# A pairwise-product recommender tower on one core: b tile dropped, the last y-x tile split, relu folded into the sum

### What does this kernel compute?

```python
def _cin_layer(h, h0, W, b):
    Hn, Mn = h.shape[1], h0.shape[1]
    Wr = W.reshape(W.shape[0], Hn, Mn)
    x = jnp.einsum('bhd,bmd,ohm->bod', h, h0, Wr) + b[None, :, None]
    return jax.nn.relu(x)

e = jnp.stack([tbl_f[ids[:, f]] for f in range(32)], axis=1)     # (1024, 32, 64)
x1 = _cin_layer(e, e, W1, b1)                                     # 128 outputs
x2 = _cin_layer(x1[:, :64], e, W2, b2)                            # 128 outputs
z = jnp.sum(jnp.concatenate([x1[:, 64:], x2], axis=1), axis=-1)
h = jnp.concatenate([z, dense_ctx], axis=1)
h = jnp.maximum(h @ W_top1 + b_top1, 0.0)
h = jnp.maximum(h @ W_top2 + b_top2, 0.0)
y = h @ W_top3
```

### What was edited?

The b tile is gone: of the first layer's four product tiles, one is y tile 0 times its own copy turned by 16 partitions within the 128 (a DMA makes it), and three are y tiles 2, 1 and 3 times y tile 0, read from a copy in SBUF. ScalarE squares 32 rows of y tile 0 three times for the extra pairs. The tile of y tile 0 times copy 0 becomes a seventh group, W, that is rounded by ScalarE like the others and whose rest VectorE makes. The relu of the second result is part of VectorE's sum, as a maximum with the negated bias. The orders of TensorE, VectorE, ScalarE and GpSimd differ, and so does the order of SyncE's queue. Tables of field order and weights change to match.

```diff
+L1_WITH = (None, 2, 1, 3)
...
+GROUP_YX = (((1, 2, 3), (0,)), ((1, 2, 3), (1,)), ((1,), (2, 3)), ((2,), (2, 3)), ((3,), (2, 3)), ((0,), (1, 2, 3)),
+            ((0,), (0,)))
+A, B, X, Y, Z, E, W = range(7)
...
-BY_POOL = (B, X, Y, Z)
+BY_ENGINE = (B, X, Y, Z, W)
...
+            def turn_y(c):
+                sp.wait_ge(s_ysame, c + 1)
+                sp.dma_start(yrot[0:P - TURN, :], ysame[TURN:P, :]).then_inc(s_yrot, 16)
+                sp.dma_start(yrot[P - TURN:P, :], ysame[0:TURN, :]).then_inc(s_yrot, 16)
+
...
+            turn_y(0)
+            for t in range(TILES):
                 for g in range(PER_TILE):
-                    rotate(t * PER_TILE + g, g % 2)
-                    if g == MOVE_AT:
+                    c = t * PER_TILE + g
+                    rotate(c, g % 2)
+                    if live(c + 1):
+                        turn_y(c + 1)
+                    if g == MOVE_AT and t < TILES - 1:
                         move(t + 1)
...
+                rest_by_pool(c, X)
                 if now and later and g == MOVE_AT:
                     pool.wait_ge(s_emb, (t + 1) * 16)
-                rest_by_pool(c, X)
+                rest_by_pool(c, Z)
+                rest_by_pool(c, Y)
+                rest_by_dma(c, E)
                 if now and (g < MOVE_AT or later):
                     before = sum(SHARES[MOVE_AT:g]) if g >= MOVE_AT else FIRST_SHARE + sum(SHARES[:g])
                     for f in range(before, before + SHARES[g]):
                         gather(f)
-                rest_by_pool(c, Y)
-                rest_by_dma(c, E)
-                rest_by_pool(c, Z)
...
-            if live(c - 2):
-                use_rest(c - 2, Z, last=True)
             if live(c - 1):
-                use_round(c - 1, X)
+                use_round(c - 1, Y)
+                use_round(c - 1, W)
             if live(c + 1):
                 chunk = (g + 1) % PER_TILE
                 if chunk % (PER_TILE // QUARTERS) == 0:
@@ -459,30 +464,26 @@
                                                parts[:, chunk * DD + dd, :, :].rearrange("p k f -> p (k f)"), identb[:, :])
                 done.then_inc(s_tp, 1)
             if live(c - 1):
-                use_round(c - 1, Y)
-                use_rest(c - 1, A)
+                use_round(c - 1, X)
+                use_rest(c - 1, X)
             if live(c + 1):
                 pe.wait_ge(s_stack, c + 2)
-                nc.tensor.matmul(misc[:, :], sel[:, YS, :], stack[:, 1 - parity, :],
-                                 start=True, stop=True).then_inc(s_bgen, 1)
                 if live(c - 1):
-                    pe.wait_ge(s_whole, c)
+                    pe.wait_ge(s_product[E], c)
                 make_y(1, 0)
             if live(c - 1):
+                use_rest(c - 1, A)
                 use_round(c - 1, E)
                 use_round(c - 1, B)
+                dense_step()
+                use_round(c - 1, Z)
+                use_rest(c - 1, B)
+                use_rest(c - 1, Z)
+                dense_step()
             if live(c):
                 if past(c - 1):
                     pe.wait_ge(s_z2, c - 1)
                 use_round(c, A, first=True)
-            if live(c - 1):
-                pe.wait_ge(s_whole, c)
-                nc.tensor.matmul(before, w2w[:, :], whole[:, YS, :], start=False, stop=False).then_inc(s_wused, 1)
-                dense_step()
-                use_round(c - 1, Z)
-                use_rest(c - 1, Y)
-                use_rest(c - 1, B)
-                dense_step()
             if live(c + 1):
                 pe.wait_ge(s_p16, c + 2)
                 nc.tensor.matmul(misc[:, :], w16[:, :], p16[:, :], start=True, stop=False)
@@ -492,24 +493,25 @@
                 if live(c):
                     pe.wait_ge(s_product[Y], c + 1)
                 make_y(1, 2)
+            if live(c - 1):
+                use_rest(c - 1, Y)
+            if live(c + 1):
                 use_l1(0)
                 if live(c):
                     pe.wait_ge(s_product[Z], c + 1)
                 make_y(1, 3)
+                for n in range(1, YS):
+                    use_l1(n)
             if live(c - 1):
-                use_rest(c - 1, X)
-            if live(c + 1):
-                for j in range(1, YS):
-                    use_l1(j)
-            if live(c - 1):
-                use_rest(c - 1, E)
+                use_rest(c - 1, W)
+                use_rest(c - 1, E, last=True)
...
-            if live(c - 2):
-                act.wait_ge(s_used[Z], c - 1)
-                sum2 = acc2[:, parity, :]
-                nc.scalar.activation(sum2, sum2, ACT.Relu, bias=bias2[:, :]).then_inc(s_relu2, 1)
             if live(c + 1):
-                act.wait_ge(s_bgen, c + 2)
-                nc.scalar.copy(bsb[:, 1 - parity, :], misc[:, :]).then_inc(s_b, 1)
+                act.wait_ge(s_y, (c + 1) * YS + 1)
+                y0 = ytile(0, 1 - parity)
+                nc.scalar.copy(ysame[:, :], y0).then_inc(s_ysame, 1)
+                for to in (raw16, p16[again16, :], p16[high16, :]):
+                    nc.scalar.activation(to, y0[0:FIELDS, :], ACT.Square).then_inc(s_raw16, 1)
             if live(c):
                 round_part(c, A)
-            if live(c + 1):
-                act.wait_ge(s_raw16, c + 2)
-                for to in (again16, high16):
-                    nc.scalar.copy(p16[to, :], raw16).then_inc(s_high16, 1)
-            if live(c):
                 round_part(c, B)
...
+                round_part(c, X)
+                round_part(c, Y)
                 round_part(c, Z)
-                round_part(c, Y)
-                round_part(c, X)
+                round_part(c, W)
...
-            def make_l1(j):
-                dve.wait_ge(s_y, (c + 1) * YS + j + 1)
-                nc.vector.tensor_tensor(whole[:, j, :], ytile(j, 1 - parity), bsb[:, 1 - parity, :], ALU.mult).then_inc(s_l1, 1)
+            def make_l1(n):
+                y = L1_WITH[n]
+                if y is None:
+                    dve.wait_ge(s_yrot, (c + 2) * ROT_DONE)
+                    other = yrot[:, :]
+                else:
+                    dve.wait_ge(s_y, (c + 1) * YS + y + 1)
+                    other = ysame[:, :]
+                nc.vector.tensor_tensor(whole[:, n, :], ytile(y or 0, 1 - parity), other, ALU.mult).then_inc(s_l1, 1)
...
-            if live(c - 1):
-                if not live(c) and past(c - 1):
-                    dve.wait_ge(s_wused, c - 1)
-                nc.vector.tensor_tensor(whole[:, YS, :], ytile(0, 1 - parity), xr[:, 1 - parity, 0, :], ALU.mult).then_inc(s_whole, 1)
-            if live(c):
-                dve.wait_ge(s_x, 2 * c + 2)
-                product(c, A, parity)
             if live(c - 2):
                 if not live(c):
                     dve.wait_ge(s_z2, c - 2)
-                dve.wait_ge(s_relu2, c - 1)
+                dve.wait_ge(s_used[E], c - 1)
                 sum2 = acc2[:, parity, :]
                 if g == 2:
                     if past(t):
                         dve.wait_ge(s_zb, t)
-                    nc.vector.tensor_copy(z2[:, :], sum2).then_inc(s_z2, 1)
+                    nc.vector.tensor_scalar(z2[:, :], sum2, floor2[:, :], bias2s[:, :], ALU.max, ALU.add).then_inc(s_z2, 1)
                 else:
-                    nc.vector.tensor_tensor(z2[:, :], sum2, z2[:, :], ALU.add).then_inc(s_z2, 1)
-            if live(c + 1):
-                dve.wait_ge(s_b, c + 2)
-                make_l1(0)
-                nc.vector.tensor_tensor(raw16, ytile(0, 1 - parity)[EXTRA_Y, :], bsb[EXTRA_B, 1 - parity, :], ALU.mult)\
-                  .then_inc(s_raw16, 1)
+                    nc.vector.scalar_tensor_tensor(z2[:, :], sum2, floor2[:, :], z2[:, :], ALU.max, ALU.add).then_inc(s_z2, 1)
+            if live(c - 1):
+                dve.wait_ge(s_round[W], c)
+                if past(c - 1):
+                    dve.wait_ge(s_used[W], c - 1)
+                nc.vector.tensor_tensor(rest_of(W), product_of(W), round_of(W).bitcast(F32), ALU.subtract).then_inc(s_rest[W], 1)
+            if live(c):
+                dve.wait_ge(s_x, 2 * c + 2)
+                product(c, A, parity)
             if live(c):
                 dve.wait_ge(s_rot1, (c + 1) * ROT_DONE)
                 product(c, B, parity)
             if live(c + 1):
-                dve.wait_ge(s_high16, 2 * c + 4)
+                dve.wait_ge(s_raw16, 3 * c + 6)
                 nc.vector.tensor_tensor(p16[low16, :], raw16, p16[high16, :].bitcast(F32), ALU.subtract).then_inc(s_p16, 1)
             if live(c):
                 dve.wait_ge(s_rot2, (c + 1) * ROT_DONE)
                 dve.wait_ge(s_rot3, (c + 1) * ROT_DONE)
-                for k in (X, Y, Z):
-                    product(c, k, parity)
+                product(c, Y, parity)
+                product(c, X, parity)
             if live(c + 1):
-                for j in range(1, YS):
-                    make_l1(j)
-            if live(c):
+                make_l1(0)
```

(111 more changed lines are left out.)

7 lines of the change are left out of this document (removed), and 6 rows, old and new, of the table Y_TURN.

### What did one profiled run look like?

How to read it: one execution, slowest core, us unless ns; L and a number is a source line. 1 busy time by engine, 2 the same in 40 slices (tenths; PEclk the granted TensorE clock), 3 DMA queues, 4 the chain that set the end, 5 groups by cost and what they waited for, 6 DMA issues and landing times.

```text
span 2203.3 us, 24806 instructions
## 1 busy us (share of the span) xinstructions
PE 2137.9 (97%) x8428; PEld 1436.0 (65%) x8428; DVE 1888.2 (86%) x1950; ACT 1586.0 (72%) x1816; POOL 1875.6 (85%) x1052
## 2 busy tenths in 40 slices
PE   0999999999999999999999999999999999999999
PEld 0566666666666666666666666666666666666665
DVE  2889899889998899888898889988898888998882
ACT  1776777777776777767777777777777778777663
POOL 7888898898998899888898889889898887777772
PEclk9999999999999999999999999999999999999999
DMA  3667767677666776677766686677776676666662
GB/s 80 161 148 168 182 150 154 144 187 168 150 150 151 181 169 150 148 164 167 165 151 147 167 189 143 150 155 175 169 160 145 149 184 162 146 142 144 151 140 55
DMA packets 113200, 339.33 MB, mean 154 GB/s; under 512 B 22641, under 2 KB 23409, under 8 KB 110130
## 3 DMA queue, kind: packets, MB, share of 16 engines
q0 software_dynamic: 47360, 226.53, 51.4%
q1 hardware_dynamic: 65714, 111.22, 15.7%
HBM read 11.56 MB, written 0.00 MB: 5 GB/s over the span
## 4 chain that ended last, share of the span: by engine, by line
PE 95%; POOL 1%; DMA 1%; DVE 1%; issue 1%; ACT 1%; SPq 0%
PE misc L405 20%; PE acc L414 20%; PE acc L422 20%; PE acc L415 20%; PE ybank L400 5%; PE acc L480 5%; POOL emb L289 1%; PE misc L466 1%; PE misc L488 1%; PE misc L458 1%; PE ybank L380 1%; DMA xr<-xr 1%; DVE raw L643 1%; PE misc L380 0%; ACT xr L563 0%
## 5 line engine op out<-in xcount | busy, mean ns | idle before, releaser
L313 POOL TENSOR_TENSOR low<-raw,high 128x1024 fp32r<-128x1024 f32 (+1 forms) x512 | 1424.2, 2785 | 149.1 <-PE acc L422 114.9
L558 ACT CAST high<-raw 128x1024 fp32r<-128x1024 f32 (+1 forms) x512 | 565.4, 1152 | 311.9 <-DVE raw L643 307.1
L643 DVE TENSOR_TENSOR raw<-ybank,xr 128x1024 f32<-128x1024 f32 (+1 forms) x512 | 671.9, 1353 | 21.1 <-DMA xr<-xr 9.5
L414 PE MATMUL acc<-high,w2h 128*128 128x512 f32 x1152 | 516.4, 448 | 0.0
L405 PE MATMUL misc<-whole,w1t 128*128 128x512 f32 x1024 | 484.0, 595 | 0.0
L643 DVE TENSOR_TENSOR sums<-ybank,xr 128x1536 f32<-128x1536 f32 x256 | 447.4, 1748 | 9.5 <-DMA minus<-sums 8.3
L415 PE MATMUL acc<-high,w2l 128*128 128x512 f32 x1152 | 454.3, 394 | 0.0
L556 ACT ACTIVATE minus<-sums 128x1536 fp32r<-128x1536 f32 x256 | 381.4, 1490 | 3.6 <-PE acc L422 0.5
L647 DVE TENSOR_TENSOR whole<-ybank,bsb 128x512 f32<-128x512 f32 x512 | 328.7, 683 | 54.3 <-ACT bsb L576 51.4
L422 PE MATMUL acc<-low,w2h 128*128 128x512 f32 x1152 | 354.9, 416 | 0.0
L307 POOL DMA_DIRECT2D minus<-sums x256 | 281.8, 1101 | 77.7 <-PE acc L415 66.4
(11 more groups left out here) (75 smaller groups left out, 1852.5 us busy)
## 6 DMA issues: line engine op xcount, KB each, us to landing
minus<-sums POOLq DMA_DIRECT2D x256, 768.0 KB, 6.8
xr<-xr SPq DMA_DIRECT2D x128, 224.0 KB
xr<-xr SPq DMA_DIRECT2D x128, 192.0 KB
xr<-xr SPq DMA_DIRECT2D x128, 160.0 KB, 2.5
emb<-neg POOLq DMA_DIRECT2D x16, 1024.0 KB, 6.8
xr<-xr SPq DMA_DIRECT2D x128, 96.0 KB, 2.4
xr<-xr SPq DMA_DIRECT2D x128, 64.0 KB
emb<-land SPq DMA_DIRECT2D x7, 1024.0 KB, 4.6
```

The lines of the kernel that those rows point to most:

```text
L313: nc.gpsimd.tensor_tensor(rest_of(k), product_of(k), round_of(k).bitcast(F32), ALU.subtract)\
L414: nc.tensor.matmul(psum, weights[:, w, :], round_of(k)[:, i, :], start=first and i == 0, stop=False)
L558: nc.scalar.copy(round_of(k), product_of(k)).then_inc(s_round[k], 1)
L643: nc.vector.tensor_tensor(product_of(k), y, x, ALU.mult).then_inc(s_product[k], 1)
```

### How fast was the old version?

| what | value |
|---|---|
| median of 3 runs | 2205.6 us (2205.55 to 2206.45) |
| profiled execution, its own time | 2205.06 us |
| its span | 2203.3 us |
| TensorE (PE) busy | 2137.9 us, 97% of the span |
| VectorE (DVE) busy | 1888.2 us, 86% |
| GpSimd (POOL) busy | 1875.6 us, 85% |
| ScalarE (ACT) busy | 1586.0 us, 72% |
| chain that ended last | PE 95%, every other entry 1% or less |
| from one w2w product to that of the next chunk | 1104.43 to 1120.96 us |

### Did it help?

The edit cost 10.9% of the run time.

| what | before | after |
|---|---|---|
| median | 2205.85 us (2205.55 to 2206.45, 4 runs) | 2444.89 us (2443.63 to 2447.73, 4 runs) |
| ratio, with its 95% interval | | 1.1085 (1.1066 to 1.1104) |
| span of the profiled execution | 2203.3 us | 2444.1 us |
| TensorE busy, share of the span | 2137.9 us, 97% | 2179.2 us, 89% |
| VectorE busy | 1888.2 us, 86% | 2308.2 us, 94% |

The change makes the kernel 239 us slower. Busy times of the engines after, in the stretch of the earlier trace rows, in the same columns: VectorE (the third) now fills it, and TensorE (the first) does not.

A forecast was written before the change was run, and what follows sets the result against it. The prediction took TensorE to bound the kernel, busy for all 268 us of the steady part. Saving 0.38 us a chunk, 49 us in all, gave a floor of 2157 us; 3 us for waits made 2160, range 2148 to 2190 us.

The forecast's parts named there:

- TensorE's saving is 0.38 us a chunk: On TensorE, dropping b's product (0.23) and whole with w2w (0.85), adding W's three passes (0.70), saves 49 us in all.
- about 16.5 us: On TensorE before the change, the predicted length of each of 128 chunks, which fill nearly the whole span.
- VectorE trades the 24-row product for W's rest of about the same length: On VectorE, the swap leaves its work near 14.8 us a chunk, now against 16.15.
- I give back 3 us in all for such waits: Allowance of 3 us for waits from the new orders: VectorE's A product, first l1 product, A's later rounded tile.
- A's DMA ends closer to its use: A's rounded tile reaches TensorE later, so its DMA, 6.8 us to landing, ends closer to use; within the 3 us.
- VectorE becomes the limit, 16.7 us a chunk, near 2230 us: Strongest way to a slower kernel: VectorE's 14.8 us plus three new waits need 16.7 us a chunk; slower had chance 0.13.
- three small waits: On VectorE, three new waits behind DMAs and squares, some 0.6 us each, on top of 14.8 us of work a chunk.
- predicted floor: The kernel's time after TensorE's saving of 49 us, before 3 us given back for waits: 2157 us.

### Why was the prediction wrong?

**The main cause.** The forecast was 2160 us with a range of 2148 to 2190; measured were 2444.9. VectorE's new subtraction for W reads two tiles in SBUF, and in the changed order it starts while GpSimd runs a string of four subtractions, back to back. It took 4266 ns on average where the same subtraction between those strings takes 693, and in all 128 chunks it ended 0.55 to 0.56 us after the end of one of GpSimd's subtractions. VectorE was busy for 266.0 of 268 us and became the limit. With only its first operand taken from PSUM (a wrong number for that rest) the operation took 0.68 us in the middle of GpSimd's string, and the kernel 2254.2 us: 191 of the 239 us lost. Moved to a place where GpSimd issues DMAs, with nothing left out, the kernel took 2273.1 us. Added to the kernel before, as an operation whose result nobody reads, it lasted 2.6 us in the median and made that kernel 2353.3 us. With GpSimd's subtractions replaced by writes alone (wrong numbers again) it took at most 0.69 us.

The Trainium skill, SBUF — State Buffer, section "Who interferes with whom", states that a VectorE instruction with two SBUF inputs contends with a GpSimd instruction that reads SBUF, because its second input comes through a read interface that the two engines share. The traces agree: 0.68 us with one SBUF input beside GpSimd's subtractions, 4.27 us on average with two. The same page of the Trainium skill, section "SBUF: two separate sides", says that whoever starts first gets the shared pair of ports for its whole instruction. Here the wait was mostly longer than for one instruction: in 104 of 128 chunks at least one whole subtraction of GpSimd began and ended while VectorE's operation waited, up to 9.49 us where GpSimd's longest subtraction took 3.91, so there VectorE was not let in between two subtractions of a string.

**"TensorE's saving is 0.38 us a chunk": right in kind, and somewhat large.** With VectorE's operation no longer held up, an undisturbed chunk took 16.05 us against 16.38 before (medians of the distances between the same products of neighbouring chunks), 0.33 us less. Dropping the b product and the full-precision product of W was worth nearly what the distances between matmul starts had said, 42 us in 128 chunks where the prediction had 49. Its chunk of "about 16.5 us" was a long one.

**"VectorE trades the 24-row product for W's rest of about the same length": the step that failed.** The new subtraction was priced like the dropped product of 24 rows, which took 0.70 us in the kernel before; it took 4.27. That product, like every other operation on VectorE's steady path there that combines two tensors of 512 columns, reads one operand from PSUM, and all of them took 0.68 to 0.70 us. The price was right for the work (0.69 us undisturbed) and left out the wait for GpSimd, some 3.6 us a chunk. The first thing to ask was which memory each operand lies in, and what GpSimd, busy for 241 of 268 us, does at that moment.

**"I give back 3 us in all for such waits": failed as well.** The diff moved GpSimd's gathers to the end of its iteration, and the prediction's 3 us do not count what hangs on them: the last gathers of a tile gate the move of its rows, and the move gates a negation that ScalarE does ahead of its roundings. Once in each of seven tiles ScalarE stood about 8 to 10 us (54.3 us in all in the changed kernel, 66.8 with the operand in PSUM, 9.0 before). Moving the gathers to the end of the iteration in the kernel before, and nothing else, raised that wait to 63.1 us and the time to 2332.5 us, though VectorE's waits for other transfers grew too. Issuing the last gathers ahead of the move one chunk earlier, in the kernel with the subtraction moved, gave 53 us back, 2273.1 to 2220.1 us. So the late gathers are the second cause. Putting the gathers back in their old place did not help (2276.4 us with the operand in PSUM), because GpSimd's rest of Y then ended later and VectorE's product Y waited 155 us for it.

**"A's DMA ends closer to its use": no harm seen.** The accumulating DMAs landed in 5.9 us after, 6.8 before, and TensorE's longest waits do not name them.

**The way to a slower kernel that the prediction named, "VectorE becomes the limit, 16.7 us a chunk, near 2230 us": the right engine by the wrong way.** A tile of 16 chunks took 293.2 us after, 18.3 us a chunk, mainly not by three small waits but by one operation that stood.

**What stays open.** With both causes mended as far as was tried, the kernel takes 2220.1 us, still 0.7% over the one before and 63 us over the predicted floor. VectorE's waits for the rotated copies (117.5 us in all) and for the squares (59.3 us) are in that trace, but no run took one of them away. A tile is 8 us longer there than sixteen undisturbed chunks; about 6 of these lie in two chunks, each just behind an addition of 1 MB to the moved rows, in which VectorE waits some 4 us for a rotated copy. Whether the addition delays the copy was not tried; the kernel before has the same additions, and its tiles are only 0.6 us over sixteen of its steady chunks.

### What carries over to other kernels?

Price a new VectorE operation by its operands' memories too: with both in SBUF, look up what GpSimd is doing when it will start, and put it into a gap of GpSimd or keep one operand in PSUM. When a once-in-a-tile chain (gather, move, first use) shares queues with the steady work, follow it through whenever an issue moves, since an average over the span hides a stop of 9 us in each tile. Orders of several engines that were changed together may only work together: here, undoing one of them made a new wait.

### What did the runs show of the hardware?

VectorE's subtraction with both inputs in SBUF waited through up to four of GpSimd's subtractions in a row, and mostly not just for the one under way. Lengths in the changed kernel, of VectorE's and of GpSimd's (ns, least, median, greatest):

```profile
L678 DVE TENSOR_TENSOR low<-whole,high x128: 2044/4005/9486, 78.1 to 2398.2; 128x512 fp32r<-128x512 f32 x128
...
L319 POOL TENSOR_TENSOR low<-raw,high x512: 2364/2787/3909, 72.9 to 2404.5; 128x1024 fp32r<-128x1024 f32 x128, 128x1536 fp32r<-128x1536 f32 x43
```

In 121 of 128 chunks it ended behind the last subtraction of the string. In the other seven, one in each of seven tiles, it got in between two; so it did in 22 of 128 chunks where it was added to the kernel before. Timelines of GpSimd and VectorE in one of them: GpSimd's string ends at 233.27, VectorE's operation at 231.00.

```profile
225.74 7.53 POOL L319 TENSOR_TENSOR low<-raw,high 128x1024 fp32r<-128x1024 f32 x3 [1.45 <-ACT high L560]
...
228.11 2.89 DVE L678 TENSOR_TENSOR low<-whole,high 128x512 fp32r<-128x512 f32 x1 [2.75 <-ACT high L560]
```

What decides whether VectorE is let in is not shown. With memsets in place of GpSimd's subtractions, ten of 128 of VectorE's operations overlapped one, and none took over 0.69 us.

A short stop of TensorE costs more than itself. In the run with the operand in PSUM, after the 4.39 us in which TensorE stood, the granted clock (third number from the end) was 0.58 of full speed, between the two levels of 1.2 and 2.4 GHz and near the lower, in the stretch of 4 us in which it started again, and 0.99 in the next. A product of 512 columns took 0.63 us in the first stretch and 0.39 in the second:

```profile
1292.00:1296.00 4.00, 3.03 (x9) 2.27 (x10) 1.17 (x2) 3.95 (x6) 3.95 (x2) 0.58 0.24 47
1296.00:1300.00 4.00, 4.00 (x21) 3.12 (x20) 2.79 (x2) 3.42 (x6) 3.13 (x2) 0.99 0.53 160
```
